# Context of the last stage in one buffer per parity, fetched in three parts

### Which function is being tuned?

```python
x = x + _L0_xattn_ref(_layernorm(x), ctx_2048, ...)   # linear attention over the context
x = x + _L0_ffn_ref(_layernorm(x), ...)               # two of eight experts for each row
x = x + _L1_xattn_ref(_layernorm(x), ctx_2048, mask)  # softmax attention, below
x = x + _L1_ffn_ref(_layernorm(x), w1, w2, w3)        # quantized gated network

def _L1_xattn_ref(hidden_states, memory_tokens, memory_mask):
    scores = jnp.einsum('bsd,bmd->bsm', hidden_states, memory_tokens) * scale
    scores = jnp.where(memory_mask[:, None, :], scores, neg_inf)
    attn = jax.nn.softmax(scores, axis=-1)
    readout = jnp.einsum('bsm,bmd->bsd', attn, memory_tokens)
    ...
```

### Which lines change?

The two buffers of a pair become one, [125, 2, 12, 256], and each pair is fetched in three parts; a part holds four of the 12 rows of each partition, for both batches (runs of 4 KB instead of 12 KB). Each part has its own semaphore. The read-out raises a semaphore after every second of its six steps, and SyncE asks for a part of pair p+2 as soon as that part was read. The transposes go part by part, so that group 0 to 3 take the first part of both batches. To have semaphores enough, SyncE clears 20 used ones at the start of the first stage.

```diff
+PARTS = 3
+PART = SC // PARTS
+
+def load_part(eng, dst, src, m, sem):
+    rows = src.rearrange("h (p c) d -> p h c d", c=SC)
+    c = slice(m * PART, (m + 1) * PART)
+    eng.dma_start(dst[0:DMA_ROWS, :, c, :], rows[0:DMA_ROWS, :, c, :]).then_inc(sem, 16)
+    eng.dma_start(dst[DMA_ROWS:SP_, :, c, :], rows[DMA_ROWS:SP_, :, c, :]).then_inc(sem, 16)
...
         @block.sync
         def _(sp):
+            for s in mem["spent"]:
+                sp.sem_clear(s)
...
-            for b in range(2):
-                load_batch(sp, mem["ctx_second"][b], dram["ctx_2048"][b], mem["second_loaded"][b])
+            for m in range(PARTS):
+                load_part(sp, mem["ctx_second"], dram["ctx_2048"][0:2], m, mem["second_loaded"][m])
...
+        def group(g):
+
+            m, h, n = g // 4, g % 4 // 2, g % 2
+            return h, m * PART + 2 * n
...
-            def load(p, q):
-                for h in range(2):
-                    load_batch(sp, ctx_in[q][h], dram["ctx_2048"][p * 2 + h], ctx_loaded[q][h])
+            def load(p, q, m):
+                load_part(sp, ctx_in[q], dram["ctx_2048"][bass.ds(p * 2, 2)], m, ctx_loaded[q][m])
...
             def body(p, q, first, last, i=0):
                 if not last:
-                    sp.wait_ge(r_done, p + 1)
-                    load(p + 2, q)
+                    for m in range(PARTS):
+                        sp.wait_ge(part_read, p * PARTS + m + 1)
+                        load(p + 2, q, m)
                     load_mask(p + 2, q)
...
             def transpose_group(p, q, g, i):
-                h, c0 = g // NJ, 2 * (g % NJ)
-                if g % NJ == 0:
-                    pe.wait_ge(ctx_loaded[q][h], i * 32 + 32)
+                h, c0 = group(g)
+                if g % 4 == 0:
+                    pe.wait_ge(ctx_loaded[q][g // 4], i * 32 + 32)
...
-                if n == NJ - 1:
-                    last.then_inc(r_done, 1)
+                if n % 2 == 1:
+                    last.then_inc(part_read, 1)
```

More of the change, by code:

```diff
@@ L69, in prepare @@
         FULL = F2 // P
+        mem["spent"] = [x_zeroed, *x_loaded, live_zeroed, *w_loaded, bg_loaded, mask_steps, ident_ready, w_transposed, *w_copied,
+                        stats_step, stats_ready, root_ready, wk_high, w_zeroed]
         block = ctx.enter_context(nc.Block())
@@ L1245, in attention_and_network @@
         var, rstd, rt = sb("c_var", [P, 2]), sb("c_rstd", [P, 2]), sb("c_rt", [P, 2])
-        ctx_in = [mem["ctx_second"], [sb(f"c_ctx1{h}", [SP_, SC, D]) for h in range(2)]]
+        ctx_in = [mem["ctx_second"], sb("c_ctx1", [SP_, 2, SC, D])]
         mask = [sb(f"c_mask{q}", [P, S], U8) for q in range(2)]
@@ L1273, in attention_and_network @@
         gathered = [sem(f"gathered{q}") for q in range(2)]
-        ctx_loaded = [mem["second_loaded"], [sem(f"c_ctx_loaded1{h}") for h in range(2)]]
+        ctx_loaded = [mem["second_loaded"], [sem(f"c_ctx_loaded1{m}") for m in range(PARTS)]]
         mask_loaded = [sem(f"c_mask_loaded{q}") for q in range(2)]
@@ L1281, in attention_and_network @@
         pT_done, pT_act, pT_dve = sem("probsT_done"), sem("probsT_copied_act"), sem("probsT_copied_dve")
-        r_done, x3_ready = sem("readout_done"), sem("x3_ready")
+        part_read, x3_ready = sem("readout_part_done"), sem("x3_ready")
         var_ready, xq_ready, xqT_done, xqT_copied = sem("c_var_ready"), sem("xq_ready"), sem("xqT_done"), sem("xqT_copied")
@@ L1332, in _ @@
             load_mask(0, 0)
-            load(1, 1)
+            for m in range(PARTS):
+                load(1, 1, m)
             load_mask(1, 1)
@@ L1419, in transpose_group @@
                     for k in range(DC):
-                        last = nc.tensor.transpose(t_view(g)[:, c, k, :], ctx_in[q][h][:, c0 + c, k * P:(k + 1) * P],
+                        last = nc.tensor.transpose(t_view(g)[:, c, k, :], ctx_in[q][:, h, c0 + c, k * P:(k + 1) * P],
                                                    mem["ident"][0:SP_, 0:SP_])
@@ L1462, in readout @@
                         rows = slice(h * HALF, (h + 1) * HALF)
-                        last = nc.tensor.matmul(ps_rd[rows, :], probsT[:, c, rows], ctx_in[q][h][:, c, :], start=c == 0, stop=c == SC - 1)
-                if n == NJ - 1:
-                    last.then_inc(r_done, 1)
+                        last = nc.tensor.matmul(ps_rd[rows, :], probsT[:, c, rows], ctx_in[q][:, h, c, :], start=c == 0, stop=c == SC - 1)
+                if n % 2 == 1:
+                    last.then_inc(part_read, 1)
             def network_in(p):
@@ L1720, in add_readout @@
                 dve.wait_ge(soft_step, p * 2 + 2)
-                dve.wait_ge(r_done, p + 1)
+                dve.wait_ge(part_read, p * PARTS + PARTS)
                 V.scalar_tensor_tensor(x3[q][:, :], ps_rd, prec[:, 0:1], x2[q][:, :], ALU.mult, ALU.add).then_inc(x3_ready, 1)
@@ L1877, in build @@
             linear_attention(nc, mem, dram)
-        mem["ctx_second"] = [sb(f"ctx_second{h}", [SP_, SC, D]) for h in range(2)]
-        mem["second_loaded"] = [ctx.enter_context(nc.semaphore(f"second_loaded{h}")) for h in range(2)]
+        mem["ctx_second"] = sb("ctx_second", [SP_, 2, SC, D])
+        mem["second_loaded"] = [ctx.enter_context(nc.semaphore(f"second_loaded{m}")) for m in range(PARTS)]
         with ExitStack() as both:
```

### What does the profiler show before the change?

The page is one execution under the profiler, slowest core; times in us unless marked ns, Lnnn a source line. Parts: engine busy times, 40 slices in busy tenths (PEclk is TensorE's granted clock), DMA queues, the critical chain, the costliest instruction groups (busy, mean ns, idle before and its releaser), DMA issues. The chain is left out here.

```text
span 1667.7 us, 35680 instructions
## 1 busy us (share of the span) xinstructions
PE 1496.4 (90%) x11911; PEld 1330.6 (80%) x11911; DVE 1283.3 (77%) x2910; ACT 924.5 (55%) x1961; POOL 564.9 (34%) x862
## 2 busy tenths in 40 slices
PE   3999999999999999999638999999978898898895
PEld 2999999999999999999528999999955455555452
DVE  3778777787877778887688999999836677676674
ACT  2666656665665666566417777777724343343341
POOL 1333333333333333333345444444433233333321
PEclk9999999999999999999758999999989999999997
DMA  9212221222122122211055766767663646656640
GB/s 201 75 43 69 74 67 44 74 74 60 51 74 74 42 69 74 74 37 38 12 180 154 240 218 211 246 200 229 175 159 92 157 115 159 160 123 154 148 108 9
DMA packets 71399, 190.18 MB, mean 114 GB/s; under 512 B 6883, under 2 KB 55355, under 8 KB 63355
## 3 DMA queue, kind: packets, MB, share of 16 engines
q1 hardware_dynamic: 62091, 174.43, 38.1%
q0 software_dynamic: 3552, 9.70, 2.6%
q10 hardware_dynamic: 5712, 5.51, 1.0%
HBM read 180.18 MB, written 9.44 MB: 114 GB/s over the span
## 5 line engine op out<-in xcount | busy, mean ns | idle before, releaser
L269 POOL TENSOR_TENSOR ctx_lo<-ctx_first,ctx_hi 125x512 fp32r<-125x512 f32 x192 | 241.4, 1257 | 549.8 <-ACT ctx_hi L429 549.8
L40 PE MATMUL ps_g<-ctx_hi,fk_hi 125*128 125x258 f32 x768 | 219.3, 285 | 18.7 <-DVE fk_lo L517 18.7
L40 PE MATMUL ps_k<-wk_hi,cT_hi 128*125 128x256 f32 x768 | 232.2, 302 | 0.6 <-DVE cT_lo L502 0.6
L42 PE MATMUL ps_g<-ctx_hi,fk_lo 125*128 125x258 f32 x768 | 217.2, 283 | 0.0
L41 PE MATMUL ps_g<-ctx_lo,fk_hi 125*128 125x258 f32 x768 | 217.0, 282 | 0.0
L41 PE MATMUL ps_k<-wk_lo,cT_hi 128*125 128x256 f32 x768 | 216.6, 282 | 0.0
L42 PE MATMUL ps_k<-wk_hi,cT_lo 128*125 128x256 f32 x768 | 215.8, 281 | 0.0
L502 DVE TENSOR_TENSOR cT_lo<-ps_t,cT_hi 128x500 fp32r<-128x500 f32 x192 | 129.4, 674 | 100.7 <-ACT cT_hi L416 100.7
L437 ACT ACTIVATE fk_hi<-fk 125x512 fp32r<-125x512 f32 x192 | 121.6, 634 | 122.2 <-DVE fk L511 122.1
L1017 POOL CAST wo_hi<-wo 128x256 fp32r<-128x256 f32 x231 | 109.8, 480 | 174.5 <-PE ps_h L42 174.3
L1580 ACT ACTIVATE ctxT<-c_ps_t 128x500 f32<-128x500 f32 x147 | 84.5, 587 | 144.2 <-PE c_ps_t L1420 143.7
(11 more groups left out here) (305 smaller groups left out, 4240.7 us busy)
## 6 DMA issues: line engine op xcount, KB each, us to landing
ctx_first<-in_ctx SPq DMA_DIRECT2D x32, 1344.0 KB
wi<-in_L_ffn_Wi SPq DMA_DIRECT2D x21, 1408.0 KB, 7.2
wo<-in_L_ffn_Wo SPq DMA_DIRECT2D x21, 1408.0 KB, 8.9
ctx_second<-in_ctx SPq DMA_DIRECT2D x16, 1344.0 KB
c_ctx<-in_ctx SPq DMA_DIRECT2D x16, 1344.0 KB
rows_out<-ex_y ACTq DMA_DIRECT2D x21, 256.0 KB, 7.1
ctx_first<-in_ctx SPq DMA_DIRECT2D x32, 156.0 KB
c_mask<-in_mask_BxS_bk SPq DMA_DIRECT2D x32, 93.8 KB, 13.0
```

The source lines that it names most:

```text
L40: nc.tensor.matmul(out, lhs[0], rhs[0], start=start, stop=False)
L42: return nc.tensor.matmul(out, lhs[1], rhs[0], start=False, stop=stop)
L269: nc.gpsimd.tensor_tensor(mem["ctx_lo"][:, j % 3, :, 0:D], rows(j), mem["ctx_hi"][:, j % 3, :, 0:D], ALU.subtract).then_inc(clo_done, 1)
```

### What were the times without the change?

| What | us |
|---|---|
| time, median of 3 runs (1669.99 to 1673.93) | 1673.43 |
| span of the profiled execution | 1667.7 |
| TensorE matmul busy, whole span | 1496.4 (90%) |
| VectorE busy | 1283.3 (77%) |
| ScalarE busy | 924.5 (55%) |
| GpSimd busy | 564.9 (34%) |
| landing of one mask DMA (93.8 KB), median from issue | 13.0 |
| landing of one DMA of expert weights `wi` (1408.0 KB), median from issue | 7.2 |

### Faster or slower?

The kernel now needs 2.7% less time.

The changed kernel takes 1626.81 us (1625.58 to 1627.98) against 1671.71 us of the kernel before on the same chip: ratio 0.9727, 95% interval 0.9714 to 0.974, or 44.9 us less. The profiled executions' spans are 1623.8 and 1667.7 us, 43.9 us apart. The forecast was faster, but by less: 1643 us with a range from 1636.

The account below looks back on a forecast made before the run. The prediction took TensorE to bound the last stage. It counted 29 us of waits for context coming back and 1 us from earlier masks, with no work added, and forecast 1643 us, range 1636 to 1653.

Parts of the forecast that it names:

- The wait was on the path, and removing it shortens the stage: Last stage, 1281 to 1626 us: TensorE bounds it, and 32.9 us of its gaps are transposes waiting for context.
- The wait comes from when the load is asked for: Context load: asked for only after the read-out ended (1448.20); with thirds, the first is asked for 8.2 us earlier.
- Parts land in time in spite of 4 KB runs: Context loads: a third is 1.0 MB, 1.4 MB land in 7.2 us, so each part should precede its transposes.
- a rate halved by the shorter runs: Context loads: 13.0 us landing becomes 26, the stage loses about 13 us, 1686 us; chance of slower 0.03.
- I count 2.2 us of each 2.5, over 13 periods: 29 us: TensorE's waits for context in the last stage: 2.2 us of each 2.5 comes back over 13 periods, 29 us.
- the softmax: Last stage: no new bound, since its exponential waits behind the copy of the first transposes and moves forward with them.
- the clock of TensorE after the wait: TensorE's granted clock behind waits for context in the last stage: the prediction has no term for it.
- Earlier masks free VectorE, counted at 1 us: Mask load: queues behind one part instead of all 3 MB, which may free VectorE a little, 1 us.

### Why was the prediction right in direction and too small?

**The main cause.** Before the change TensorE stood about 2.5 us in 13 of 14 periods because the first 1.5 MB of context, asked for at the end of the read-out, landed that much after TensorE wanted it. The change makes the first piece smaller and asks for it earlier, and either brings back nearly all. With the context of a pair fetched in two halves of 1.5 MB, each asked for as soon as it was read, the kernel took 1626.88 us; in thirds of 1.0 MB, all asked for as late as before, 1630.79 us; with both means 1626.81 us; and in halves asked for late 1677.86 us, which is the time of the kernel before (1674.13 us beside it).

**The wait was on the path, and removing it shortens the stage: right.** The 32.9 us of waits for context became none, and a period, one pair of batches, went from 25.03 to 21.99 us on the mean.

**"The wait comes from when the load is asked for": half of it.** The early ask removes the wait, as said. But thirds asked for late had only 4.8 us of such waits left of 32.9, so the size of the piece that is waited for was as good a handle. The prediction saw the landing time of a third only as a condition, not as a second cure.

**Parts land in time in spite of 4 KB runs: right.** The prediction took each part to land before its transposes need it, and named a rate halved by the shorter runs as the way to a slower kernel. With 4 KB runs no wait for context was left. With 6 KB runs in halves asked for late the waits were 37.2 us instead of 32.9, but the times of the two kernels do not part (ratio 1.0012, interval 0.9992 to 1.0032): a slightly slower landing is possible and not shown, and nothing came near a halved rate.

**"I count 2.2 us of each 2.5, over 13 periods: 29 us": the step that failed.** This term was too small, and no reason was given for keeping 0.3 us of each wait back; the one period read for it had a wait of 2.0 us, and the 13 waits have a mean of 2.5. Measured over 14 periods (13 with a wait), the time from the end of the network's input to the first transposes of context went from 2.34 us on the mean to an overlap of 0.17 us: 2.51 us each, 35.1 us. Nothing was kept back by the softmax: the exponential moved forward by as much as the transposes, as these two periods show, one before and one after. It begins 1.16 us after the first transposes (1431.72) before the change, and 1.15 us after them (1412.53) in the changed kernel:

```profile
1432.88 1.63 ACT L1600 ACTIVATE probs<-scores,c_ntop,exp_scale 128x1500 f32<-128x1500 f32 x1
...
1413.68 1.64 ACT L1620 ACTIVATE probs<-scores,c_ntop,exp_scale 128x1500 f32<-128x1500 f32 x1
```

The extra 0.17 us per period is overlap: the transposes now run into the modelled end of the matmul ahead of them instead of starting afresh.

**Put at nothing, without a reason: the clock of TensorE after the wait.** In five of the 13 periods with a wait the granted clock fell to 0.50 behind it. Two periods of the kernel before, one after a wait of 2.02 us and one after a wait of 2.04 us (TensorE busy, granted clock, DMA share, GB/s):

```profile
1429.70:1431.72 2.02, 0.00 (x0) 1.00 0.78 189
1431.72:1433.47 1.75, 1.75 (x12) 0.77 0.99 323
1433.47:1435.40 1.93, 1.93 (x10) 0.50 0.99 253
...
1456.87:1458.60 1.73, 1.73 (x15) 1.00 1.09 305
1458.60:1460.50 1.90, 1.49 (x14) 1.00 0.97 252
```

In the first, the way from the first transposes to those of the probabilities took 3.71 us, in the second 2.93. In each of the five periods the whole way from the first transposes to the first read-out took 6.28 to 6.29 us, in the other periods 5.29 to 5.30: a fall cost 1.0 us. As a mean over all 14 periods, the way to the probabilities became (3.19 - 2.98) and the way from there to the read-out (2.45 - 2.36) shorter, 0.30 us together, 4.2 us. 0.50 is the lower of the clock's two levels, 1.2 GHz, and 1.00 is 2.4 GHz; a number between them is the mean of a stretch in which it changed. The Trainium skill, "TensorE: Matmul & The Clock Gate", Part 1, has the same two levels, and the trace agrees. In the changed kernel the steady part of the stage has no such wait, and its granted clock is 1.00. With thirds asked for late, where no wait was over 1.0 us, the clock did not fall either; in halves asked for late, with waits of 2.3 to 3.4 us, it fell again.

**Earlier masks free VectorE, counted at 1 us: mis-sized.** The part from the first read-out to the turn of the network's hidden rows became 0.23 us shorter per period (10.15 to 9.92), 3.2 us. Before, GpSimd turned the mask into a bias beside VectorE's two adds of the expert rows in all 13 periods with a wait, as here:

```profile
1463.38 0.48 DVE L1676 SCALAR_TENSOR_TENSOR x<-back,weight,xs 128x256 f32<-128x256 f32 x1
1463.51 2.50 POOL L1364 TENSOR_SCALAR mask_bias<-c_mask 128x1500 f32<-128x1500 uint8 x1 [8.41 <-DMA c_mask<-in_mask_BxS_bk]
1464.01 2.26 DVE L1679 SCALAR_TENSOR_TENSOR x<-back,weight,x 128x256 f32<-128x256 f32 x1 [0.16 <-DVE x L1676]
```

In those 13 periods the adds took 21.4 us longer in all than at 0.48 us each, as much as VectorE's busy time fell by (21.3 us); only 3.2 us of it came out on TensorE's path. After the change the mask is a bias before that, and no add takes over 0.49 us. With GpSimd's pass held back in the changed kernel until it met an add (2.2 to 2.5 us instead of 0.48), the period grew from 21.99 to 22.30 us, which shows that such a stall has this price. The Trainium skill, "SBUF — State Buffer", section "Who interferes with whom", says that a VectorE instruction with two inputs in SBUF contends with a GpSimd instruction that reads SBUF, and that the order of issue decides which of the two is held up. Both adds have two such inputs, and the trace agrees: in the rows above GpSimd's pass, issued behind the first add, takes 2.50 us (its median in the changed kernel is 2.28), and the second add, issued behind that pass, ends 0.26 us after it.

**The sum.** 35.1 + 4.2 + 3.2 = 42.5 of the 43.9 us between the two profiled executions; of the rest, 1.3 us lie outside the 14 periods. The forecast's 29 + 1 = 30 us had the first term 6 us too small, the clock not at all and the masks 2 us too small.

### What carries over to other kernels?

When an engine waits for a prefetch by a little each period, compare when the first piece lands with when it is wanted: a smaller first piece and an earlier ask are two cures, one may do, and waiting for everything throws about half of the gain away (1653.07 us, with the early ask but the first transposes held until all three thirds were there). Splitting gives both at little cost where the consumer works in order. And count a wait on TensorE at more than its listed length: behind it the clock may fall, and what lands late (here a mask) can push another engine's work into a collision.

### What did the runs show of the hardware that was not expected?

The granted clock fell to 0.50 after a wait of 2.02 us (1429.70) and stayed at 1.00 after one of 2.98 us (1328.53 to 1331.51; 1.00 from 1333 to 1335 us), so the length of the wait alone did not decide it. The landing grew less than the bytes: from the issue of its second DMA to the transposes that waited for it, a first piece of 1.5 MB (runs of 12 KB) took 8.0 to 8.9 us in the kernel before, and one of 1.0 MB (runs of 4 KB) 6.2 to 7.3 us where thirds were asked for late; in both, the rest of the context was issued right behind.
